# Attention block on one core: loads requested in mid-step, y freed by chunks, and an eviction moved ahead of a wait

### What is the reference?

```python
y = (x - mean) / jnp.sqrt(var + EPS)          # mean, var over the whole image
y = y * gn_weight[None, :, None, None] + gn_bias[None, :, None, None]
qkv = y.reshape(b, c, s).transpose(0, 2, 1) @ qkv_w.T + qkv_b
q, k, v = jnp.split(qkv, 3, axis=-1)          # 4 heads of 128
attn = jax.nn.softmax(jnp.einsum('bhqd,bhkd->bhqk', q, k) * scale, axis=-1)
o = jnp.einsum('bhqk,bhkd->bhqd', attn, v)    # then o @ out_w.T + out_b
return x + o
```

### What does the change do?

- SyncE asks for weights and for x after the scores of the step are complete (`scores_ready`), ahead of the wait for the step's squares (`blocks_ready`) and their four saves, where before both came behind the saves. All four chunks of x are asked for in step 1, where before two were asked for at the start of the image. The weights of head 3 are asked for in step 2, where before it was behind the saves of step 1.
- In step 4 TensorE computes the two halves of `vt` of head 3 interleaved by chunks of y, and counts each chunk as used (`y_used`); ScalarE writes the next image's `y_hi` chunk by chunk as they are used.
- VectorE evicts one projection of the step ahead of the wait for the saved squares and the four transposes.
- At the start, y of the first image is made ahead of the split of the weights of head 1, and the weights of head 2 are asked for ahead of the saves of units 1 and 2.

```diff
 # SyncE
-            for n in (1, 2):
-                sp.wait_ge(blocks_ready, TILES * (n + 1))
-                save_blocks(n)
             sp.wait_ge(w_saved, 4 * DMA_DONE)
             sp.wait_ge(w_loaded[0], DMA_DONE)
             sp.wait_ge(w_loaded[1], DMA_DONE)
+            load_weights(2, FIRST.count(("q", 0, 1)))
+            for n in (1, 2):
+                sp.wait_ge(blocks_ready, TILES * (n + 1))
+                save_blocks(n)
...
-                if not last:
-                    sp.wait_ge(y_ready, CC * (b + 1))
-                    load_x(0)
-                    load_x(1)
...
                     if n + AHEAD < UNITS or not last:
-                        sp.wait_ge(blocks_ready, TILES * UNITS * b + TILES * (n + AHEAD + 1))
-                        save_blocks(n + AHEAD)
+                        sp.wait_ge(scores_ready, TILES * UNITS * b + TILES * (n + AHEAD + 1))
+                        sp.sem_inc(sp_turn, 1)
                     if n == 1 and not last:
-                        load_x(2)
-                        load_x(3)
-                    if n == 1:
+                        sp.wait_ge(y_ready, CC * (b + 1))
+                        for c in range(CC):
+                            load_x(c)
+                    if n == 2:
                         load_weights(3, place.count(("vt", 1, 1)))
                     if n in (3, 5) and not last:
                         load_weights((n + 5) // 2, place.count(("vt", (n + 1) // 2, 1)))
                     if n == 7 and not last:
                         load_weights(2, place.count(("vt", NEXT, 1)))
+                    if n + AHEAD < UNITS or not last:
+                        sp.wait_ge(blocks_ready, TILES * UNITS * b + TILES * (n + AHEAD + 1))
+                        save_blocks(n + AHEAD)
...
-            load_weights(2, START_N)
 # ScalarE
             weights(0)
-            weights(1)
             for c in range(CC):
                 y_part(0, c)
-            for i in range(2, HEADS + 1):
+            for i in range(1, HEADS + 1):
                 weights(i)
...
                     if s == 4 and not last:
-                        act.wait_ge(ring_ready, place.count(("vt", 3, 1)))
                         for c in range(CC):
+                            if c < CC - 1:
+                                act.wait_ge(y_used, (CC - 1) * b + c + 1)
+                                act.sem_inc(act_turn, 1)
+                            else:
+                                act.wait_ge(ring_ready, place.count(("vt", 3, 1)))
+                                act.sem_inc(act_turn, 1)
                             y_part(b + 1, c)
 # VectorE
             weights(0)
-            weights(1)
             for c in range(CC):
                 y_part(0, c)
+            weights(1)
             weights(2)
...
                     if results and results[0][0] == "mean":
                         finish_next()
+                    if results:
+                        finish_next()
                     if scored:
                         saved(b, s + AHEAD - 1)
 # TensorE
+                def last_values():
+
+                    both = ("vt", 3, 0), ("vt", 3, 1)
+                    pe.wait_ge(ring_free, place.count(both[1]) - RING)
+                    for c in range(CC):
+                        for result in both:
+                            done = project_y(psum_of(place, result), 3, V, result[2], PASSES * c, PASSES * (c + 1))
+                            if c == CC - 1:
+                                done.then_inc(ring_ready, 1)
+                        if c < CC - 1:
+                            done.then_inc(y_used, 1)
...
-                    for result in results:
-                        fill(result)
+                    if s == 4 and not last:
+                        fill(results.pop(0))
+                        last_values()
+                    else:
+                        for result in results:
+                            fill(result)
```

More of the change, by code:

```diff
@@ L202, in attention_program @@
         act_turn = sem("act_turn")
+        y_used = sem("y_used")
+        sp_turn = sem("sp_turn")
         staged = [blocks[:, :, :, :].rearrange("p g c n -> p (g c n)")[:, 0:PIECE],
@@ L299, in _ @@
             save_blocks(0)
-            for n in (1, 2):
-                sp.wait_ge(blocks_ready, TILES * (n + 1))
-                save_blocks(n)
-            sp.wait_ge(w_saved, 4 * DMA_DONE)
-            sp.wait_ge(w_loaded[0], DMA_DONE)
-            sp.wait_ge(w_loaded[1], DMA_DONE)
             def load_weights(h, free_at):
@@ L311, in load_weights @@
                              ).then_inc(w_loaded[h % 2], DMA_DONE)
+            sp.wait_ge(w_saved, 4 * DMA_DONE)
+            sp.wait_ge(w_loaded[0], DMA_DONE)
+            sp.wait_ge(w_loaded[1], DMA_DONE)
+            load_weights(2, FIRST.count(("q", 0, 1)))
+            for n in (1, 2):
+                sp.wait_ge(blocks_ready, TILES * (n + 1))
+                save_blocks(n)
             def batch(b, last):
```

### What did one profiled run look like?

The page is one execution under the profiler, slowest core; times in us unless marked ns, Lnnn a source line. Parts: engine busy times, 40 slices in busy tenths (PEclk is TensorE's granted clock), DMA queues, the critical chain, the costliest instruction groups (busy, mean ns, idle before and its releaser), DMA issues.

```text
span 3156.8 us, 40264 instructions
## 1 busy us (share of the span) xinstructions
PE 2947.6 (93%) x12864; PEld 2388.4 (76%) x12864; DVE 2015.6 (64%) x2581; ACT 1472.3 (47%) x2126; POOL 1902.5 (60%) x1130
## 2 busy tenths in 40 slices
PE   5899899898999999999999999989989999998996
PEld 4678787787877878878777777878778787787875
DVE  6575766657666575766657667576665756666562
ACT  4354544535445454544535445444454544535352
POOL 4565656656666475665657557565665756646564
PEclk9899999999999999999999999999999999999998
DMA  6768767677777767868677686776777778686765
GB/s 235 236 208 247 254 216 257 224 233 256 227 259 228 247 217 246 282 194 276 210 235 269 214 281 212 244 256 224 248 238 238 235 237 268 208 278 204 240 227 171
DMA packets 265782, 747.99 MB, mean 237 GB/s; under 512 B 18720, under 2 KB 18720, under 8 KB 257312
## 3 DMA queue, kind: packets, MB, share of 16 engines
q1 hardware_dynamic: 130320, 477.16, 48.2%
q10 hardware_dynamic: 135312, 268.46, 24.9%
HBM read 437.27 MB, written 308.28 MB: 236 GB/s over the span
## 4 chain that ended last, share of the span: by engine, by line
PE 54%; DMA 23%; issue 8%; DVE 6%; POOL 5%; ACT 2%; SPq 1%; ACTq 1%; DVEq 0%; POOLq 0%
PE ring L770 27%; DMA turned<-squares_dram 20%; PE attended L770 13%; PE bank L770 13%; POOL turned L397 4%; DVE y_lo L607 2%; DVE neg_max L612 1%; DMA squares_dram<-blocks 1%; DVE blocks L620 1%; ACT turned_hi L482 1%; DMA out_dram<-rows 1%; DVE bn L579 1%; POOL probs L391 1%; SPq L293 1%; ACT y_hi L461 1%
## 5 line engine op out<-in xcount | busy, mean ns | idle before, releaser
L397 POOL TENSOR_TENSOR turned<-turned,turned_hi 128x1024 fp32r<-128x1024 f32 x512 | 1229.8, 2431 | 107.7 <-ACT turned_hi L482 106.8
L391 POOL TENSOR_SCALAR probs<-probs,row_scale 128x1024 f32<-128x1024 f32 x512 | 576.6, 1128 | 1101.0 <-DVE row_scale L616 1100.5
L476 ACT ACTIVATE probs<-bank,neg_max 128x1024 f32<-128x1024 f32 x512 | 572.3, 1118 | 1081.5 <-DVE neg_max L612 1053.4
L770 PE MATMUL ring<-y_hi,w_now 128*128 128x512 f32 x3072 | 974.7, 392 | 19.3 <-DVE y_lo L607 9.1
L612 DVE TENSOR_REDUCE neg_max<-bank 128x1 f32<-128x1024 f32 x512 | 609.8, 1216 | 202.5 <-PE bank L770 191.7
L770 PEld LDWEIGHTS ring<-y_hi,w_now 128*128 128x128 f32 x3072 | 580.4, 189 | 146.0 <-issue 14.8
L482 ACT ACTIVATE turned_hi<-turned 128x1024 fp32r<-128x1024 f32 x512 | 519.7, 1052 | 360.3 <-DMA turned<-squares_dram 360.2
L620 DVE STREAM_TRANSPOSE blocks<-probs 128x1024 f32<-128x1024 f32 x512 | 632.2, 1236 | 77.7 <-DMA squares_dram<-blocks 65.1
L770 PE MATMUL ring<-y_lo,w_now 128*128 128x512 f32 x1536 | 600.2, 391 | 0.0
L770 PE MATMUL bank<-k_hi,q_hi 128*128 128x512 f32 x1024 | 422.8, 413 | 85.4 <-ACT probs L476 72.5
L770 PE MATMUL attended<-turned_hi,v_hi 128*128 128x512 f32 x1024 | 414.4, 405 | 85.4 <-POOL turned L397 84.9
(11 more groups left out here) (57 smaller groups left out, 2602.7 us busy)
## 6 DMA issues: line engine op xcount, KB each, us to landing
squares_dram<-blocks SPq DMA_DIRECT2D x512, 512.0 KB, 8.1
turned<-squares_dram ACTq DMA_DIRECT2D x256, 1024.0 KB, 10.2
w_now<-w_split_dram SPq DMA_DIRECT2D x62, 1536.0 KB, 13.2
x_in<-x_dram SPq DMA_DIRECT2D x64, 512.0 KB, 8.0
rows<-x_dram SPq DMA_DIRECT2D x128, 256.0 KB, 5.6
out_dram<-rows SPq DMA_DIRECT2D x128, 256.0 KB, 8.9
w_split_dram<-w_now SPq DMA_DIRECT2D x2, 1536.0 KB, 8.9
blocks<-w_qkv_dram SPq DMA_DIRECT2D x2, 768.0 KB, 8.2
```

What stands on the lines that cost most here:

```text
L391: pool.tensor_scalar(probs[:, t, :], probs[:, t, :], row_scale[:, t:t + 1], 1.0, ALU.mult, ALU.mult).then_inc(probs_ready, 1)
L397: pool.tensor_tensor(turned[:, :, pair, :], turned[:, :, pair, :].bitcast(F32), turned_hi[:, :, pair, :].bitcast(F32), ALU.subtract).then_ ...
L476: act.activation(probs[:, t, :], scores_of(t), ACT.Exp, bias=neg_max[:, t:t + 1], accum_out=row_sum[:, t:t + 1]).then_inc(exp_ready, 1)
L770: done = nc.tensor.matmul(psum, left, right, start=(m == 0), stop=(m == final))
```

### How long did it take before?

| | |
|---|---|
| measured time, median of 3 | 3174.81 us (3170.0 to 3185.31) |
| profiled execution, own time | 3158.57 us |
| profiled execution, span | 3156.8 us, mean granted TensorE clock 0.979 |
| TensorE busy (PE) | 2947.6 us (93%) |
| VectorE (DVE) | 2015.6 us (64%) |
| GpSimd (POOL) | 1902.5 us (60%) |
| ScalarE (ACT) | 1472.3 us (47%) |
| DMA | 237 GB/s mean, 747.99 MB |
| `turned` load, issue to landing | 10.2 us median for 1024 KB, 256 of them |
| `w_now` load, issue to landing | 13.2 us median for 1536 KB, 62 of them |
| `x_in` load, issue to landing | 8.0 us median for 512 KB, 64 of them |

### What was expected?

TensorE was taken to bound the kernel; about 90 us at the seam plus about 5 at the start, less 30 for moved requests, made about 65 us less: 3110 us, between 3065 and 3165; faster 0.74, same 0.14, slower 0.12.

### What happened to the run time?

New time over old: 1.0458, so slower.

The changed kernel takes 3325.91 us (median of 3 runs, 3309.42 to 3331.09) where the kernel before took 3174.81 us: a ratio of 1.0458, 95% interval 1.0387 to 1.0528. It is slower by about 151 us; 3110 us was forecast.

A forecast was written before the change was run, and what follows sets the result against it.

The forecast's parts named there:

- What bounds the kernel: Whole kernel: TensorE bounds it, an image taking about 191 us with TensorE idle for only a few of them.
- the seam of steps 4 and 5: TensorE's wait for exponentials, about 4 us an image; VectorE reaches the maxima late after the next image's y.
- The gain at that seam, 6 us an image: Steps 4 and 5: earlier weights, freed chunks and moved eviction nearly cover the wait and its clock, about 90 us over 15 images.
- The moved eviction, a gain of 0.7 us: VectorE at the seam of steps 4 and 5: evicting a projection earlier gains it another 0.7 us.
- The price of the moved requests, 2 us an image: Weights beside an earlier second turned load, four x chunks at once in step 1: 30 us more waiting for turned low parts.
- The way to a slower time that the prediction named, at 3226 us: Turned load of four steps stretched by 3.2 us, half exposed, 96 us; only half of 90 us won; slower 0.12 overall.
- About 5 us at the start: Start of the run: the change was to save about 5 us there, besides the gain per image.

### Why was the prediction wrong?

The forecast was 3110 us, 65 us less than before; measured were 3325.91 us, 151 us more.

**The main cause.** An image has eight steps, one for each unit. The weights (1.5 MB) asked for in mid-step are in flight beside the second half of the turned probabilities in steps 3 and 7. That half lands 14.3 and 15.0 us after its issue, where it took 10.4 and 9.3 us. On ScalarE the second `k_hi` and `q_hi` stand behind that half in program order though they don't need it, so `k_lo`, the ring of PSUM banks and the next scores all wait: steps 3 and 7 take 6.2 and 4.7 us longer, 10.9 of the 12.0 us that an image lost (9.1 us of it are left with the early eviction taken out). Moving the weights alone cost 96 us (3264.04 us, against 3168.22 us for the kernel before, measured again beside it). With the weights held until that half had landed the kernel took 3136.02 us, and with the weights beside it but ScalarE's `k_hi` and `q_hi` moved ahead of it, 3135.07 us: it takes both, the late landing and the order behind it. In the last of these it is step 7 that shows it, 29.9 us instead of 35.1 with the load as late as before; in step 3 the load was no longer late. The Trainium skill, PSUM — Partial Sum Buffer, Engine vs sequencer instructions, says that ScalarE's queue is strictly first in, first out; the trace agrees, with 6.33 us of idle time ahead of the late half and the ready `k_hi` behind it. It says too, in DMA: Bandwidth & Descriptors, Queues, rings and completion order, that each DMA engine takes turns between the queues that have work; the landing of about 14.5 us with the weights beside it, against 9.3 without, agrees with that.

**The second cause.** The eviction moved ahead of the squares costs 67 us by itself (3235.56 against 3168.22 us). Undoing it in the changed kernel gives 3254.95 us, undoing the requests gives 3232.29 us: each leaves the other's loss. Alone, the eviction loses in steps 1, 2, 6 and 8; in the changed kernel, against the same without it, in steps 2, 3, 5 and 7 (1.1, 1.1, 1.8 and 0.7 us).

**What bounds the kernel, and the seam of steps 4 and 5: right in kind.** The prediction said that the weights delay the second turned load of step 4 by 3 us and that this can be won back. That load fell from 14.1 to 10.3 us.

**The gain at that seam, 6 us an image: mis-sized.** With the weights moved alone, step 5 fell from 27.9 to 25.9 us but step 4 grew from 20.7 to 21.6: 1.1 us an image for the two. The changed kernel without the early eviction has the same 25.9 us, and its wait for the exponentials is 54.4 us, where it was 72.5 before:

```profile
PE bank L776 <- ACT probs L478: 54.4, 18, 8.0
```

With the eviction in, step 5 takes 27.7 us and that wait 90.8 us: it took back what had been won.

Two things in the traces bear on the size. The prediction held that ScalarE could not begin y before the end of `vt` of head 3, at about 1153, so that the freed chunks would help. In the kernel before, the last product of that `vt` began at 1149.63, and y began at 1153.86, right behind the high parts of the late half (1151.95 to 1153.97):

```profile
1149.63 0.39 PE L770 MATMUL ring<-y_hi,w_now 128*128 128x512 f32 x1
1153.86 4.26 ACT L461 ACTIVATE y_hi<-x_in,vec 128x1024 fp32r<-128x1024 f32 x4
```

ScalarE began y 18.9 us into step 4 before, 14.9 with the weights moved alone and 14.2 with the chunks freed as well (in the changed kernel without the eviction). So the chunks gave under a microsecond. Then VectorE's `y_lo`: the four of an image began 2.6 us earlier with the weights moved alone, but took about 9.8 us where they had taken 7.5 (medians of 13 images), and ended only 0.3 us earlier. In the image of the changed kernel shown here they took 8.80 us, where four times the median of 1.27 us would be 5.1. The first one starts while GpSimd makes two low parts:

```profile
1206.17 4.76 POOL L399 TENSOR_TENSOR turned<-turned,turned_hi 128x1024 fp32r<-128x1024 f32 x2
1206.79 8.80 DVE L613 SCALAR_TENSOR_TENSOR y_lo<-x_in,vec,y_hi 128x1024 fp32r<-128x1024 f32 x4
1215.52 2.34 DVE L618 TENSOR_REDUCE neg_max<-bank 128x1 f32<-128x1024 f32 x2
```

(Timelines of GpSimd and VectorE in step 4 of the changed kernel.) The maxima of step 5 come behind it, and TensorE waits for them as before. Where the late landing was avoided, the moved weights did gain, 32 us in all: 3136.02 us, against 3168.49 us for the kernel before beside it.

**The moved eviction, a gain of 0.7 us: the wrong sign.** The step looked at the wait for the squares (65.1 us in the whole run) and not at what the evicted projection itself waits for. ScalarE writes its high half only after two exponentials and two high parts, so in an ordinary step VectorE now idles 2.31 us where it had run the first transpose; in step 8 it idles 5.08 us for the rows of x. The wait for the squares did fall, by 32 us; the waits for `k_hi`, `q_hi` and the rows grew by 235 us. At the seam the last transpose of step 4 ends 18.9 us into the step in the changed kernel and 17.7 without the early eviction, and `y_lo` and the maxima stand behind it.

**The price of the moved requests, 2 us an image: mis-sized, and on another path.** It was about 9 us, in two steps: with the early eviction taken out, steps 3 and 7 of the changed kernel are 5.1 and 4.0 us longer than before. The prediction put the price down to more waiting for the turned low parts, but that wait fell from 84.9 to 56.8 us. The time appeared in the ring and at the scores, behind ScalarE's order. The way to a slower time that the prediction named, at 3226 us, was the right way in kind: it had the load late by 3.2 us in four steps, half of it exposed, where it was late by 3.9 and 5.7 us in two steps and all or most of it was exposed. It left the eviction's share out.

**About 5 us at the start: there, and larger.** Step 1 of the first image begins at 99.1 us after the change and at 99.2 us before it, but takes 19.7 us instead of 28.2. TensorE's one wait for weights, in that step, is gone; in the kernel before it was:

```profile
PE ring L770 <- DMA w_now<-w_split_dram: 7.0, 1, 7.0
```

The freed chunks, the moved x and the new start together are worth little more than this: with the early eviction in both, the kernel that also had the freed chunks and the new start took 3232.29 us against 3235.56; with the moved weights in both, the one that also had these and the moved x took 3254.95 us against 3264.04.

### What carries over to other kernels?

Before a transfer is moved to an idle-looking moment, list what else is in flight then, and what stands behind the consumer of that other transfer in its engine's program: here a load that was 4 to 6 us late held up work that had nothing to do with it. Before an instruction is moved ahead of a wait, look up what it waits for itself; a wait of 0.5 us a step on average (65.1 us in 128 steps) is not worth removing if the moved instruction idles 2.3 us in each step and 5 us in one. Where such an order has to stay, either hold the request until the urgent load has landed, or put the work that is ready first: each alone turned the kernel with the weights moved, 3264 us, into one of about 3136 us here.

### What did the runs show of the hardware?

One `y_lo` of VectorE took from 1.27 to 5.24 us. All its durations in the changed kernel:

```profile
L613 DVE SCALAR_TENSOR_TENSOR y_lo<-x_in,vec,y_hi x64: 1271/1273/5235, 18.3 to 3057.0; 128x1024 fp32r<-128x1024 f32 x64
```

(ns, least, median, most.) All 20 that begin under one of GpSimd's low parts are long, and they end about 1 us after it or after the next one; the two other long ones (2.2 and 2.1 us), at the start of the run, overlap GpSimd's normalisation of x. Those of 5.2 us overlapped two low parts back to back. The order of the two engines in step 4 was not changed in any run, so that this is what holds it is read from the traces alone. The Trainium skill, SBUF — State Buffer, Who interferes with whom, states that a VectorE instruction with two inputs in SBUF contends with a GpSimd instruction that reads SBUF; `y_lo` reads `x_in` and `y_hi`, both in SBUF, and the trace agrees, with 1.27 us apart from GpSimd's work and up to 5.24 us under it.
